# Vision tower with attention and routed experts: the order of token embedding and scores in the attention steps

## The diff under test

In steps that embed tokens, TensorE issues the scores ahead of the token matmul. VectorE does mask and maximum ahead of the token's bias and statistics, in all steps also ahead of the second norm; GpSimd subtracts the maximum ahead of the token's rstd and residual base. ScalarE's order is as it was.

```diff
@@ tensor, step_a
                 if s in TOKEN_IN:
+                    scores(s)
                     token(TOKEN_IN[s])
-                    scores(s)
                     probs_t(s - 1)
                     values_two(s - 1)
@@ vector, step_a
+                masked(s)
+                largest(s)
                 if s in TOKEN_IN:
                     dve_token(TOKEN_IN[s])
-                masked(s)
                 if s - 1 in PROJECT_IN:
                     dve_norm2(PROJECT_IN[s - 1])
                 if s in TOKEN_IN:
                     dve_norm1(TOKEN_IN[s])
-                largest(s)
                 dve_values(s - 1)
@@ gpsimd, step_a
+                pool_below(s)
                 if s in TOKEN_IN:
                     pool_rstd1(TOKEN_IN[s])
                     pool_base(TOKEN_IN[s])
-                pool_below(s)
                 if s - 1 in PROJECT_IN:
                     pool_keep(PROJECT_IN[s - 1])
```

## What the kernel has to compute

```python
# 64 images, 36 tokens each, width 256
h = silu(patches @ W1 + b1) @ W2 + b2            # token embedding
q, k, v = heads(layernorm(h) @ q_w, k_w, v_w)    # 16 heads of 16
scores = where(masked, -inf, q @ k.T / 4)        # causal, inside one image
h = h + (softmax(scores) @ v) @ o_w + o_b
h = h + ffn(layernorm(h))                        # shared expert + top 2 of 8 experts
```

## Baseline

| what | value |
|---|---|
| time, median of 3 runs | 514.83 us (513.11 to 514.94) |
| the profiled execution | 513.66 us, span 511.8 us |
| TensorE matmul busy | 489.9 us (96%) |
| VectorE, ScalarE, GpSimd busy | 258.7, 192.6, 211.7 us |
| one group's scores, in the chain | 1.30 us (L620) |
| one token matmul, in the chain | 0.86 us (L552) |
| token bias add, statistics, their aggregate on VectorE | 0.41, 0.43, 0.18 us |
| rstd on GpSimd (L1534, L1536) in step 9 | 0.22 and 1.02 us |
| start of steps 2, 3, 8, 9 on TensorE | 48.13, 58.09, 110.09, 120.06 us |

### Its profile

One profiled execution on the slowest core, in us unless ns is written; L12 is line 12 of the kernel. 1 busy time (PEld: TensorE's weight loads), 2 busy tenths in 40 slices (PEclk: granted clock), 3 DMA queues, 4 the chain that ended last, 5 costly groups with the idle time before them and its releaser, 6 DMA issues.

```text
span 511.8 us, 13884 instructions
## 1 busy us (share of the span) xinstructions
PE 489.9 (96%) x4739; PEld 426.2 (83%) x4740; DVE 258.7 (51%) x695; ACT 192.6 (38%) x503; POOL 211.7 (41%) x273
## 2 busy tenths in 40 slices
PE   7989999999999998988999999999999999999997
PEld 4768788887888877766777888999999999999886
DVE  0547774766667666755345573233333233333184
ACT  1223444343434443444443532444343434434221
POOL 1223575645566565643347770222323323232200
DMA  8821202067000000000553242122222222221393
GB/s 261 242 70 39 63 3 63 2 218 302 3 1 3 1 2 3 3 2 3 238 237 108 106 171 85 54 73 75 62 83 63 76 69 72 74 62 53 113 347 126
DMA packets 36882, 46.45 MB, mean 91 GB/s; under 512 B 11233, under 2 KB 32770, under 8 KB 36450
## 3 DMA queue, kind: packets, MB, share of 16 engines
q1 hardware_dynamic: 31106, 34.37, 20.7%
q0 software_dynamic: 3792, 10.51, 5.9%
q10 hardware_dynamic: 1936, 0.92, 0.7%
HBM read 31.70 MB, written 14.08 MB: 89 GB/s over the span
## 4 chain that ended last, share of the span: by engine, by line
PE 88%; DVE 3%; POOL 2%; ACT 2%; issue 2%; DMA 1%; ACTq 0%; DVEq 0%
PE low L905 15%; PE high L916 15%; PE low L686 12%; PE high L580 9%; PE bank L522 7%; PE bank L853 6%; PE low L620 5%; PE high L645 3%; PE low L676 2%; PE bank L552 2%; PE low L634 2%; PE low L662 2%; PE bank L895 2%; DMA arena<-in_patch 1%; PE bank L713 1%
## 5 line engine op out<-in xcount | busy, mean ns | idle before, releaser
L1621 POOL DMA_INDIRECT away<-routed,etok x43 | 48.8, 1136 | 123.7 <-DVE routed L1469 123.7
L905 PEld LDWEIGHTS low<-routed,arena 128*128 128x128 f32 x688 | 83.5, 192 | 2.9 <-issue 0.8
L905 PE MATMUL low<-routed,arena 128*128 128x128 f32 x688 | 83.8, 275 | 0.6 <-ACT routed L1101 0.6
L916 PE MATMUL high<-arena,routed 128*128 x344 | 81.2, 379 | 0.0
L916 PEld LDWEIGHTS high<-arena,routed 128*128 128x128 f32 x344 | 62.1, 190 | 6.7
L1109 ACT ACTIVATE routed<-low,be1c 128x128 f32<-128x128 f32 x172 | 49.2, 368 | 20.1 <-issue 18.3
L1469 DVE TENSOR_TENSOR routed<-high,arena 128x256 f32<-128x256 f32 x43 | 18.3, 425 | 75.2 <-PE high L916 75.2
L580 PE MATMUL high<-x_all,wattn 128*128 128x216 f32 (+1 forms) x264 | 52.6, 346 | 1.8 <-ACT x_all L971 1.4
L580 PEld LDWEIGHTS high<-x_all,wattn 128*128 128x128 f32 x264 | 45.5, 190 | 3.5 <-ACT x_all L971 2.1
L1016 ACT ACTIVATE arena<-low,cols 128x256 f32<-128x256 f32 x68 | 26.7, 477 | 54.0 <-PE low L686 54.0
L1101 ACT COPY routed<-bank 128x256 f32<-128x256 f32 x43 | 16.0, 373 | 75.7 <-PE bank L895 75.7
(11 more groups left out here) (163 smaller groups left out, 774.1 us busy)
## 6 DMA issues: line engine op xcount, KB each, us to landing
routed<-slots SPq DMA_DIRECT2D x43, 132.0 KB, 2.1
we<-in_we SPq DMA_DIRECT2D x1, 4096.0 KB, 17.3
arena<-in_we SPq DMA_DIRECT2D x1, 4096.0 KB, 12.1
we<-away SPq DMA_DIRECT2D x9, 256.0 KB, 5.6
arena<-away SPq DMA_DIRECT2D x9, 256.0 KB, 6.9
out_acc<-resid SPq DMA_DIRECT2D x8, 256.0 KB, 5.6
slots<-pad SPq DMA_DIRECT2D x8, 132.0 KB
ws<-in_ws SPq DMA_DIRECT2D x2, 512.0 KB, 7.4
```

Of the source, the lines that this page charges most:

```text
L905: last = mm(bank[2 + G.par][:, c * P:(c + 1) * P], up_w[G.par][:, k, c * P:(c + 1) * P], xe_t[G.par][:, k, :], start=k == 0, stop=k == CD - 1)
L916: last = mm(bank[6 + G.par][:, 0:D], ehid_t[G.par][:, c, :], we2[:, ds(e * (CH * D) + c * D, D)], start=c == 0, stop=c == CH - 1)
L1621: G_.indirect_dma_start(out=away, out_offset=bass.IndirectOffsetOnAxis(ap=etok[G.r][:, 0:1], axis=0), in_=eout[G.r][:, :], in_offset=None) ...
```

## A guess before measuring

TensorE was taken as nearly always busy, so only its idle time counts. The terms 5.2 + 2.6 + 0.7 + 3 = 11.5 us, less about 1 for overlaps, gave 525.3 us, 8 in 10 between 520.0 and 530.0.

## Timing with the edit

Run time went up by 3.8%.

The changed kernel takes 533.04 us (531.92 to 538.78, four runs) where the kernel before takes 514.87 us: ratio 1.0376, interval 1.0335 to 1.0417. That is 18.2 us slower; the forecast was 525.3 us with a range up to 530.0. The profiled execution of the changed kernel has a span of 530.2 us (511.8 before).

What follows compares the result with a forecast made beforehand.

Steps and rivals of the forecast that it cites:

- Direction and what bounds the kernel: Attention steps: TensorE nearly always busy, so only its idle time counts; the change is slower, chance 0.90.
- The late norm in steps 3, 9 and 15: Transpose of the normalized token, embedding steps without a patch unit: norm ends later, 1.75 us each, 5.2 us.
- The late norm in the steps with a patch unit: Ten steps: transpose comes about 5.7 us after step start, norm ready at 5.9 to 6.1; 0.3 us each, 3 us.
- The queries' copy in steps 2, 8 and 14: Scores wait for VectorE's copy of the queries, nothing else filling the time: 0.87 us each, 2.6 us.
- Six other even steps have the output projection between; about 0.1 us each, 0.7 us: Scores' wait for the queries' copy, with the output projection between: about 0.1 us each, 0.7 us.
- Nothing counted back for the earlier softmax: TensorE waited only 2.6 us for normalized probabilities and ScalarE's exponential queues behind a later copy, so no gain counted.
- The 1 us taken off for overlaps: Whole sum: about 1 us subtracted from 11.5 us because the counted terms overlap.
- The other side, 512.5 us if the norm's chain fits: Norm's chain fits TensorE's time and early maximum removes 2.6 us of probability-transpose waits: 512.5 us; faster given 0.04.

Runs made afterwards that it cites:

- TensorE's half alone: Against the kernel before, only TensorE's scores moved ahead of the token matmul, VectorE and GpSimd keeping their order; 540.94 us, ratio 1.0507.
- VectorE's and GpSimd's half alone: Against the kernel before, only mask, maximum and subtraction moved ahead of the token's norm, TensorE keeping token matmul before scores; 546.37 us, ratio 1.0617.

## Afterwards

### Why the prediction had the direction right and the time too low

The main cause of the 18.2 us is that with the scores first TensorE runs into waits for VectorE that the token matmul used to cover or to start early. TensorE's waits in the attention steps grew from 13.2 to 29.9 us, 16.7 us, in three parts: 8.7 us at the transpose of the normalized token (1.5 to 10.2), 6.7 us at the scores for the residual add, and 2.7 us at the scores for the queries' copy; smaller waits fell by 1.4 us in sum.

- **Direction and what bounds the kernel: right.** TensorE is nearly always busy there, so its new idle time is the loss. In the changed kernel and six variants of it, its waits and its clock give the span over that of the kernel before to within 1.6 us.
- **The late norm in steps 3, 9 and 15, put at 1.75 us each: right.** The transpose waited 2.15 us in each of them, 0.50 before: 1.65 us more. Inside this chain a term was off: the last step of the reciprocal deviation on GpSimd was taken at 1.02 us, as in step 9 before, and took 0.57. Longer gaps between the other links gave half of this back: from the start of the scores to the end of the norm it was 5.92 us where 6.14 were counted. TensorE came to the transpose 0.11 us earlier, so the close agreement is in part luck.
- **The late norm in the steps with a patch unit (in which TensorE embeds patches besides), put at 0.3 us each in ten: right in kind, a little small.** It is 0.39 to 0.43 us in nine of them, 3.7 us. With the other term, 8.7 us measured where 8.2 were counted.
- **The queries' copy in steps 2, 8 and 14, put at 0.87 us each: right.** It is 0.89 us each, 2.7 us.
- **"Six other even steps have the output projection between; about 0.1 us each, 0.7 us": the step that failed.** These 0.7 us and nothing for the odd steps were all that was counted at the scores besides steps 2, 8 and 14; 6.7 us were measured, 6.0 of the 7.7 us by which the forecast was too low. The step took the projection for a cover, since it fills TensorE's time while the queries are copied. But the projection is itself read out of bank 3 by VectorE's residual add, and the scores write banks 0 to 3. With the token matmul first, that read (0.42 us and its signals) was over before the scores began (120.50 and 120.84 us in step 9); with the scores first TensorE waits 0.61 us, in 11 steps, odd ones too. With the projection written to bank 5 for the steps up to 15, this wait fell to 0.6 us, the wait for the norm stayed at 10.2, and the time was 529.7 us in place of 533.0. The wait stands in the code of `scores`, for `x1_done`; the count looked only at the wait for the queries. The Trainium skill, on the page "PSUM — Partial Sum Buffer", section "PSUM bank collisions raise a hardware error", says that two engines must be kept apart by bank and quadrant of partitions, not by address. No run here shows it: the scores and the projection share columns of bank 3 too, so this wait is due by address as well, and other columns of that bank were not tried.
- **Nothing counted back for the earlier softmax: nearly right.** The wait for the normalized probabilities fell by 0.8 us (2.6 to 1.8), and a wait at the first step's token by 1.3 us.
- **The 1 us taken off for overlaps: wrong.** The terms fell in different places of the step and did not cover each other.
- **The clock was not in the sum.** Its mean was 0.997 in the changed kernel's profile, by estimate 1.6 us of 530.2.
- **The other side, 512.5 us if the norm's chain fits:** by its own terms, 514.83 less 2.6, it is 512.2. The chain did not fit.

Why mask and maximum were moved too, the halves show. With TensorE's half alone the kernel took 540.9 us: the transposes of the values write banks that the mask must first have read, and waited 18.0 us for it. With VectorE's and GpSimd's half alone it took 546.4 us: the token's norm came 21.2 us too late in sum, and TensorE's clock, with a mean of 0.972, was at half behind each of the three longest waits. Neither half's cost is a part of the whole's: the mask's early place saves the 18.0 us that the early scores would cost, and the early scores halve the norm's lateness that the early mask causes.

Behind the late norm, as step 9 shows it, stands one fact. Before, VectorE had the token's bias and statistics (about 1.1 us) to do while TensorE computed the scores. After, it has nothing until the scores end (0.90 us of idle time ahead of the mask in step 9), and then mask, maximum, statistics, two norms and the copy of the values are due one after the other. Taking the maximum out of the front halved the norm's wait, 10.2 to 5.1 us, but the time stayed at 534.0 us, since the value matmuls then waited for their copy, 5.6 us in 13 steps. With the projection's bank changed as well it was 528.6 us, still 13.3 us above the kernel before. Putting back GpSimd's order alone left the waits at 29.8 us (531.2 us), so the early subtraction is worth little. The 2.7 us for the queries' copy are read from the trace; no variant took them away. Whether some order with the scores first reaches the time of before stays open.

### What to carry to other kernels

Before moving a matmul to the front of a step, list all the semaphores it waits for and what released each just before, those that guard its output banks too: the instruction that moves back may have been their cover. When two producers feed one consumer engine in turn, the order that lets that engine work on the first while the second runs can be worth more than the earlier start of the longer chain, as it was here. Halves of a reordering over several engines can each cost more than the whole, so their costs are not to be added.

### What the runs showed of the hardware that was not expected

- TensorE's clock fell to half in or behind some idle stretches of 2 to 3 us and not others. In the kernel with VectorE's and GpSimd's half alone it was 0.50 after each of three waits, of 2.83, 2.83 and 2.82 us (ends at 66.60, 138.63 and 210.48). In the changed kernel three waits of 2.15 us ended at 64.04, 132.81 and 201.59. The clock stayed at 1.00 from 62 to 68 and from 130 to 138 us, and fell only after the last, in these stretches (TensorE busy, weight loads, VectorE, ScalarE, GpSimd, clock, DMA share, GB/s):

```profile
202.00:205.00 3.00, 2.54 (x12) 1.93 (x11) 2.06 (x4) 0.95 (x2) 2.48 (x2) 0.70 0.00 0
205.00:207.00 2.00, 2.00 (x54) 1.92 (x54) 0.00 (x0) 0.75 (x3) 0.32 (x1) 0.59 0.00 0
207.00:209.00 2.00, 1.98 (x11) 1.53 (x9) 0.79 (x2) 1.66 (x4) 0.00 (x0) 1.00 0.00 0
```

  The two levels there are 1.2 and 2.4 GHz. The Trainium skill, on the page "TensorE: Matmul & The Clock Gate", section "What's actually happening", has the same two levels and the lower one after idleness; by that rule the fall belongs behind a wait, and the trace agrees for this one (0.70 and 0.59 after 201.59); no fall followed the two like waits.
- A token matmul took 1.13 us behind the scores (step 9) and 1.03 us behind the projection. In return the transposes of the values began without a gap, where before they had 0.11 us of issue ahead of them (from 123.07 to 123.18 in step 9).
